# Routed expert tiles cut into quarters by expert, and both up products of the shared half tile in one bank

**Profiler page.** The page is one execution under the profiler, slowest core; times in us unless marked ns, Lnnn a source line. Parts: engine busy times, 40 slices in busy tenths (PEclk is TensorE's granted clock), DMA queues, the critical chain, the costliest instruction groups (busy, mean ns, idle before and its releaser), DMA issues.

```text
span 371.0 us, 7450 instructions; the slowest of 8 cores (364.0 to 371.0 us)
## 1 busy us (share of the span) xinstructions
PE 306.0 (82%) x3084; PEld 202.9 (55%) x3084; DVE 223.3 (60%) x397; ACT 184.9 (50%) x282; POOL 89.8 (24%) x70
## 2 busy tenths in 40 slices
PE   3686978796877596868868866979999999999996
PEld 2364444543762284435433433458967767876783
DVE  4337547754479536185877687764348497663663
ACT  2347676756587432525433652552544827535330
POOL 4063950101200552490013354000000000026400
PEclk9999899999896989896995995999999999999999
DMA  7979699205940026617000005602004644900001
GB/s 135 303 239 283 234 273 321 87 5 170 288 164 2 0 90 203 230 43 297 3 2 0 2 2 171 256 2 87 3 0 136 206 152 191 312 29 1 2 2 57
DMA packets 10130, 46.22 MB, mean 125 GB/s; under 512 B 1376, under 2 KB 1376, under 8 KB 10096
## 3 DMA queue, kind: packets, MB, share of 16 engines
q1 hardware_dynamic: 10096, 45.74, 37.9%
HBM read 45.12 MB, written 0.52 MB: 123 GB/s over the span
## 4 chain that ended last, share of the span: by engine, by line
PE 60%; DVE 20%; ACT 8%; DMA 6%; issue 4%; SPq 1%; POOL 0%; DVEq 0%; ACTq 0%
PE bank L1563 20%; PE bank L1576 10%; PE bank L758 6%; DMA sb_stage<-attn_w 6%; PE bank L1334 3%; PE bank L1378 3%; PE bank L766 3%; PE bank L1199 3%; PE bank L784 2%; DVE sb_work L990 2%; DVE sb_rowmax L966 2%; ACT sb_freg L434 1%; PE bank L1358 1%; ACT sb_work L1404 1%; PE bank L850 1%
## 5 line engine op out<-in xcount | busy, mean ns | idle before, releaser
L454 POOL TENSOR_TENSOR sb_wreg<-sb_stage,sb_wreg 128x1024 bf16<-128x1024 f32 (+1 forms) x19 | 45.1, 2382 | 156.6 <-ACT sb_wreg L432 155.9
L1563 PE MATMUL bank<-sb_yhi_reg,sb_freg 128*128 128x256 bf16 x256 | 44.9, 273 | 0.7 <-DVE sb_ylo_reg L1636 0.7
L432 ACT CAST sb_wreg<-sb_stage 128x1024 bf16<-128x1024 f32 (+1 forms) x28 | 33.9, 1230 | 12.7 <-PE bank L1576 6.4
L1563 PE MATMUL bank<-sb_ylo_reg,sb_freg 128*128 128x256 bf16 x128 | 34.9, 273 | 0.0
L758 PE MATMUL bank<-sb_yhi_reg,sb_wreg 128*128 128x256 bf16 x128 | 28.3, 314 | 7.1 <-DVE sb_wreg L443 2.4
L1563 PE MATMUL bank<-sb_yhi_reg,sb_wreg 128*128 128x256 bf16 x192 | 33.8, 273 | 0.0
L575 POOL TENSOR_TENSOR sb_rstd<-sb_var,sb_neghalf 128x1 f32<-128x1 f32 x12 | 8.1, 679 | 87.4 <-DVE sb_var L563 87.4
L1563 PEld LDWEIGHTS bank<-sb_yhi_reg,sb_freg 128*128 128x128 bf16 x256 | 25.0, 98 | 4.3 <-DVE sb_ylo_reg L1636 0.9
L1431 DVE TENSOR_REDUCE sb_rowmax<-bank 128x1 f32<-128x512 f32 x32 | 20.6, 686 | 10.8 <-PE bank L1334 10.3
L1563 PE MATMUL bank<-sb_ylo_reg,sb_wreg 128*128 128x256 bf16 x96 | 26.2, 273 | 0.0
L434 ACT ACTIVATE sb_freg<-sb_stage 128x1536 fp8e4<-128x1536 f32 x16 | 22.8, 1479 | 1.4 <-DMA sb_stage<-mlp_w 1.4
(11 more groups left out here) (185 smaller groups left out, 687.2 us busy)
## 6 DMA issues: line engine op xcount, KB each, us to landing
sb_stage<-moe_w SPq DMA_DIRECT2D x28, 768.0 KB, 6.2
sb_stage<-mlp_w SPq DMA_DIRECT2D x16, 768.0 KB, 9.4
sb_stage<-attn_w SPq DMA_DIRECT2D x16, 512.0 KB, 12.2
sb_x<-x SPq DMA_DIRECT2D x2, 256.0 KB, 2.8
sb_bias_o<-attn_bo SPq DMA_DIRECT2D x1, 512.0 KB, 15.5
sb_context<-ctx SPq DMA_DIRECT2D x1, 512.0 KB, 16.6
sb_ct<-ctx_t SPq DMA_DIRECT2D x1, 512.0 KB, 18.3
out<-sb_x SPq DMA_DIRECT2D x2, 256.0 KB, 2.1
```

The source lines that it names most:

```text
L432: nc.scalar.copy(there[0], whole).then_inc(s.hi[n], 1)
L454: nc.gpsimd.tensor_tensor(there[1], whole, there[0], ALU.subtract).then_inc(s.lo[n % SLOTS][part], 1)
L1563: ins = nc.tensor.matmul(bank[t % 2][:, 0:S], w[which][:, c, :], y[:, c, :], start=(c == 0 and k == 0), stop=(c == KC - 1 and k == 2))
```

**Timings so far.**

| what | value |
|---|---|
| median of 3 runs | 371.36 us (369.75 to 371.68) |
| the profiled execution | 372.72 us |
| its span on the slowest core (core 6) | 371.0 us |
| spans of the 8 cores | 364.0 to 371.0 us |
| PE busy | 306.0 us (82%) |
| PE weight loads | 202.9 us (55%) |
| DVE busy | 223.3 us (60%) |
| ACT busy | 184.9 us (50%) |
| POOL busy | 89.8 us (24%) |
| granted TensorE clock of core 6, mean | 0.936 |

**Reference program.**

```python
logits = xf @ gate_w.T
probs = jax.nn.softmax(logits.astype(jnp.float32), axis=-1)
topk_p, topk_i = jax.lax.top_k(probs, K)
comb = (jax.nn.one_hot(topk_i, E, dtype=jnp.float32) * topk_p[..., None]).sum(axis=1).astype(x.dtype)
h1 = jnp.einsum('nc,eic->eni', xf, w1)
h2 = jnp.einsum('nc,eic->eni', xf, w2)
h = jax.nn.silu(h1) * h2
eo = jnp.einsum('eni,eci->enc', h, w3)
y = jnp.einsum('enc,ne->nc', eo, comb).reshape(Bq, Tq, Cq)
sh = jax.nn.silu(xf @ sw1.T) * (xf @ sw2.T) @ sw3.T
return y + sh.reshape(Bq, Tq, Cq)
```

**Modification.** The hidden units of the routed experts are laid out anew: a tile holds 32 units of each of four experts, 11 tiles for experts 0 to 3 and 11 for experts 4 to 7. So two 0/1 patterns serve all 22 tiles; the step `w` makes both spread products once, before `U06`, and they stay in the two banks W. The shared half tile (tile 5) has its 64 real units of `w1` in columns 0 to 63 and its 64 of `w2` in columns 64 to 127 of one weight, so that one product of 12 matmuls in the bank H1 replaces two; SiLU reads partitions 0 to 63 and writes 64 to 127, and the hidden tile and its down product use those 64 rows. Since bank H1 of tile 5 now also holds the second factor, `up(7)` waits ahead of its first product until the hidden tile 5 is made.

```diff
--- before.py
+++ after.py
@@ -28,6 +28,9 @@
 E = 8
 EI = 352
 SHARED_TILES = -(-2 * EI // P)
+HALF_TILE = SHARED_TILES - 1
+HALF = 2 * EI - HALF_TILE * P
+EXPERT_TILES = EI // HD
 ROUTED_TILES = E * EI // P
 TILES = SHARED_TILES + ROUTED_TILES
 TILE_W = 2 * KC * P + H
@@ -163,7 +166,7 @@
     },
     "experts": {
         "PE": """
-T0 H H k0 k1 H k2 T1 H U00 U01 U02 G U03 U04 U05 D00 D01 D02 X D03 U06 U07 U08 D04 D05 U09 D06 D07 U10 U11 D08 U12
+T0 H H k0 k1 H k2 T1 H U00 U01 U02 G U03 U04 U05 D00 D01 D02 X D03 w U06 U07 U08 D04 D05 U09 D06 D07 U10 U11 D08 U12
 D09 D10 D11 U13 U14 D12 D13 U15 U16 U17 U18 D14 U19 D15 U20 D16 D17 D18 D19 U21 U22 D20 D21 U23 U24 D22 U25 D23 U26
 U27 D24 D25 D26 D27
 """.split(),
@@ -223,7 +226,7 @@
         self.ones16 = sb("ones16", [P, P], BF16)
         self.negpad = sb("negpad", [P, 2, NT, G, HD], BF16)
         self.negrow = sb("negrow", [P, 2, S], BF16)
-        self.selreg = sb("selreg", [P, ROUTED_TILES * P], BF16)
+        self.selreg = sb("selreg", [P, 2 * P], BF16)
         self.context = sb("context", [P, NT, H], F32)
         self.gw16 = sb("gw16", [P, 2, KC, E], BF16)
         self.lane = sb("lane", [P, E], F32)
@@ -540,10 +543,10 @@
     nc.gpsimd.memset(sel, 1.0).then_inc(s.zeroed, 1)
     pool.wait_ge(s.zeroed, 6)
     nc.gpsimd.affine_select(out=sel, in_=sel, compare_op=ALU.is_ge, fill=0.0, base=0,
-                            pattern=[[1, ROUTED_TILES * P]], channel_multiplier=-EI).then_inc(s.zeroed, 1)
+                            pattern=[[1, 2 * P]], channel_multiplier=-HD).then_inc(s.zeroed, 1)
     pool.wait_ge(s.zeroed, 7)
-    nc.gpsimd.affine_select(out=sel, in_=sel, compare_op=ALU.is_ge, fill=0.0, base=EI - 1,
-                            pattern=[[-1, ROUTED_TILES * P]], channel_multiplier=EI).then_inc(s.sel_ready, 1)
+    nc.gpsimd.affine_select(out=sel, in_=sel, compare_op=ALU.is_ge, fill=0.0, base=HD - 1,
+                            pattern=[[-1, 2 * P]], channel_multiplier=HD).then_inc(s.sel_ready, 1)
 
 
 BN_STEPS = 3
@@ -1508,6 +1511,16 @@
         up = w[:, 0:2 * KC * P].rearrange("p (w c n) -> p w c n", w=2, c=KC)
         return up[:, 0], up[:, 1], w[:, 2 * KC * P:]
 
+    @staticmethod
+    def rows(t):
+
+        return slice(P - HALF, P) if t == HALF_TILE else slice(0, P)
+
+    @staticmethod
+    def seconds(t):
+
+        return t + 1 - (t >= HALF_TILE)
+
 
 GATE_STEPS = 16
 
@@ -1544,20 +1557,16 @@
         w_hi, w_lo = Experts.weights(m, t, 0), Experts.weights(m, t, 1)
         if t == 0:
             pe.wait_ge(s.g_lo, NT)
-        if t == SHARED_TILES:
-            pe.wait_ge(s.comb_ready, 2)
-            pe.wait_ge(s.sel_copied, 32)
         pe.wait_ge(*converted(s, MOE0 + t // 2, t % 2))
-        for which, bank, full, freed in ((0, x.H1, s.h1_full, s.silu_done), (1, x.H2, s.h2_full, s.hid_ready)):
+        products = ((0, x.H1, s.h1_full, s.silu_done), (1, x.H2, s.h2_full, s.hid_ready))
+        if t == HALF_TILE:
+            products = products[:1]
+        for which, bank, full, freed in products:
             if t >= 2:
                 pe.wait_ge(freed, t - 1)
-            if which == 1 and t >= SHARED_TILES:
-                n = t - SHARED_TILES
-                if n >= 2:
-                    pe.wait_ge(s.scaled, n - 1)
-
-                nc.tensor.matmul(x.W[t % 2][:, 0:S], m.selreg[:, n * P:(n + 1) * P], x.comb_t, start=True, stop=True)\
-                  .then_inc(s.wide_full, 1)
+            if which == 0 and t == HALF_TILE + 2:
+
+                pe.wait_ge(s.hid_ready, HALF_TILE + 1)
             for c in range(KC):
                 for k, (w, y) in enumerate(((w_hi, m.yt_hi), (w_hi, m.yt_lo), (w_lo, m.yt_hi))):
                     ins = nc.tensor.matmul(bank[t % 2][:, 0:S], w[which][:, c, :], y[:, c, :],
@@ -1570,17 +1579,26 @@
 
             pe.wait_ge(s.g_step, 1)
         pe.wait_ge(s.hid_lo, t + 1)
+        units = Experts.rows(t)
         for i in range(NT):
             rows = slice(i * P, (i + 1) * P)
             for k, (hid, w) in enumerate(((x.h_hi, 0), (x.h_hi, 1), (x.h_lo, 0))):
-                ins = nc.tensor.matmul(x.O[i][:, :], hid[t % 4][:, rows], w3[w], start=(t == 0 and k == 0),
+                ins = nc.tensor.matmul(x.O[i][:, :], hid[t % 4][units, rows], w3[w][units, :], start=(t == 0 and k == 0),
                                        stop=(t == TILES - 1 and k == 2))
             if t == TILES - 1:
                 ins.then_inc(s.eo_full, 1)
         if t < TILES - 1:
             ins.then_inc(s.down_done, 1)
 
-    steps = {"T": turn, "G": logits, "X": turn_gates, "U": up, "D": down, "H": lambda: keep_warm(nc, m, x.H2[1]),
+    def widen():
+
+        pe.wait_ge(s.comb_ready, 2)
+        pe.wait_ge(s.sel_copied, 32)
+        for k in range(2):
+            ins = nc.tensor.matmul(x.W[k][:, 0:S], m.selreg[:, k * P:(k + 1) * P], x.comb_t, start=True, stop=True)
+        ins.then_inc(s.wide_full, 1)
+
+    steps = {"T": turn, "G": logits, "X": turn_gates, "w": widen, "U": up, "D": down, "H": lambda: keep_warm(nc, m, x.H2[1]),
              "k": lambda step: warm_in_chain(pe, nc, m, s, x.H2[1], x.norm, step)}
     for item in order("experts", "PE"):
         steps[item[0]](*whole_number(item))
@@ -1609,13 +1627,16 @@
         if t >= 2:
 
             act.wait_ge(s.hid_ready, t - 1)
-        nc.scalar.activation(x.silu[t % 2], x.H1[t % 2][:, 0:S], ACT.Silu).then_inc(s.silu_done, 1)
+        units = Experts.rows(t)
+        count = units.stop - units.start
+        nc.scalar.activation(x.silu[t % 2][units, :], x.H1[t % 2][0:count, 0:S], ACT.Silu).then_inc(s.silu_done, 1)
 
     def upper_hidden(t):
         act.wait_ge(s.hid_ready, t + 1)
         if t >= 4:
             act.wait_ge(s.down_done, t - 3)
-        nc.scalar.copy(x.h_hi[t % 4], x.hid[t % 4]).then_inc(s.hid_hi, 1)
+        units = Experts.rows(t)
+        nc.scalar.copy(x.h_hi[t % 4][units, :], x.hid[t % 4][units, :]).then_inc(s.hid_hi, 1)
 
     steps = {"T": turned, "E": gate_exponentials, "X": take_gates, "s": silu, "h": upper_hidden}
     for item in order("experts", "ACT"):
@@ -1681,19 +1702,25 @@
     def hidden(t):
         b = t % 2
         v.wait_ge(s.silu_done, t + 1)
-        scaled = x.silu[b]
+        scaled, other, units = x.silu[b], x.H2[b], Experts.rows(t)
         if t >= SHARED_TILES:
             n = t - SHARED_TILES
-            v.wait_ge(s.wide_full, n + 1)
-            nc.vector.tensor_tensor(x.gated[b], x.silu[b], x.W[b][:, 0:S], ALU.mult).then_inc(s.scaled, 1)
+            if n == 0:
+                v.wait_ge(s.wide_full, 1)
+            nc.vector.tensor_tensor(x.gated[b], x.silu[b], x.W[n // EXPERT_TILES][:, 0:S], ALU.mult).then_inc(s.scaled, 1)
             v.wait_ge(s.scaled, n + 1)
             scaled = x.gated[b]
-        v.wait_ge(s.h2_full, t + 1)
-        nc.vector.tensor_tensor(x.hid[t % 4], scaled, x.H2[b][:, 0:S], ALU.mult).then_inc(s.hid_ready, 1)
+        if t == HALF_TILE:
+            other = x.H1[b]
+        v.wait_ge(s.h2_full, Experts.seconds(t))
+        nc.vector.tensor_tensor(x.hid[t % 4][units, :], scaled[units, :], other[units, 0:S], ALU.mult)\
+          .then_inc(s.hid_ready, 1)
 
     def lower_hidden(t):
         v.wait_ge(s.hid_hi, t + 1)
-        nc.vector.tensor_tensor(x.h_lo[t % 4], x.hid[t % 4], x.h_hi[t % 4], ALU.subtract).then_inc(s.hid_lo, 1)
+        units = Experts.rows(t)
+        nc.vector.tensor_tensor(x.h_lo[t % 4][units, :], x.hid[t % 4][units, :], x.h_hi[t % 4][units, :], ALU.subtract)\
+          .then_inc(s.hid_lo, 1)
 
     def add_output(i):
         v.wait_ge(s.eo_full, i + 1)
@@ -1792,12 +1819,18 @@
 
     def hidden_rows(shared, routed):
 
-        return np.concatenate([np.pad(shared, ((0, SHARED_TILES * P - shared.shape[0]), (0, 0))), routed.reshape(-1, H)])
+        whole = HALF_TILE * P
+        half = np.pad(shared[whole:], ((P - HALF, 0), (0, 0)))
+        quarters = routed.reshape(2, E // 2, EXPERT_TILES, HD, H).transpose(0, 2, 1, 3, 4).reshape(-1, H)
+        return np.concatenate([shared[:whole], half, quarters])
 
     up1 = hidden_rows(a["L1_ffn_sw1"], a["L1_ffn_w1"])
     up2 = hidden_rows(a["L1_ffn_sw2"], a["L1_ffn_w2"])
     down = hidden_rows(a["L1_ffn_sw3"].T, a["L1_ffn_w3"].transpose(0, 2, 1))
     tiles = []
+    above = slice(HALF_TILE * P, SHARED_TILES * P - HALF)
+    below = slice(SHARED_TILES * P - HALF, SHARED_TILES * P)
+    up1[above], up1[below] = up1[below].copy(), up2[below]
     for t in range(TILES):
         at = slice(t * P, (t + 1) * P)
         tiles.append(np.concatenate([rows(up1[at].T).reshape(P, KC * P), rows(up2[at].T).reshape(P, KC * P), down[at]], 1))
```

**Estimate beforehand.** The prediction took TensorE, fully busy between 300 and 320 us, to set the expert stage's pace. It summed 371.36 - 2.18 - 1.31 + 0.15 = 368.0 us, range 366.6 to 369.4 us.

**Effect.** Run time went down by 0.72%.

The changed kernel took 370.0 us (median of 17 runs, 366.49 to 370.65). The kernel before, run beside it 17 times, took 372.19 us, not the 371.36 us of its first three runs. The ratio is 0.9928, 95% interval 0.9906 to 0.9951: by the ratio 2.7 us faster, with an interval of 1.8 to 3.5 us, where the medians lie 2.2 us apart.

A forecast was written before the change was run, and what follows sets the result against it.

The forecast's parts named there:

- Removed matmuls come off the end one for one, 2.18 + 1.31 us: Expert stage on TensorE: dropping 20 of 22 spread products saves 2.18 us, and 12 matmuls of tile 5 save 1.31 us.
- One new wait, at tile 7, of 0.1 to 0.2 us: First product of tile 7 must wait for hidden tile 5, forecast ready at 278.08 us; TensorE arrives about 277.96 us, stalling once.
- The down product of the half tile keeps its columns and so its time: Tile 5's down product on TensorE: same columns over fewer rows, so its time was assumed unchanged.
- Everything later has its slack unchanged, since both sides move together: After tile 7's wait: TensorE and its operands were taken to shift equally, so no further stall was counted.
- The base, 371.36 us: Whole-kernel time before the change, from which the forecast subtracted its gains.
- The range, 366.6 to 369.4 us: Whole changed kernel: the span given around the forecast of 368.0 us.

**Why the prediction was right in its main term and wrong in its time.**

The main cause of the measured outcome is shown. TensorE sets the pace of the expert stage, and the change takes 32 matmuls of 0.109 us off it, 3.49 us; new losses of TensorE give 0.86 us back (0.39 us ahead of tile 7, 0.21 us at the down product of the half tile, 0.21 us at that of tile 21 and 0.05 us at that of tile 18), and the expert stretch (from the first up product of the stage to the last run of down products) got 2.63 us shorter (108.17 to 105.54 us), as the whole kernel did (ratio 0.9928 of 372.19 us is 2.68 us). With the first three losses taken away the stretch came to 104.69 us, 3.48 us less than before.

- *Removed matmuls come off the end one for one, 2.18 + 1.31 us.* Right, to a few hundredths: 3.48 us came off once the three larger losses were gone. As the change stood, its parts did not keep their full worth: the two patterns alone shortened the stretch by 1.94 of 2.18 us, the half tile alone by 0.6 of 1.31 us.
- *One new wait, at tile 7, of 0.1 to 0.2 us.* Right in place and cause, too small: it cost 0.39 us, which came back when hidden tile 5 was made ahead of the conversion. TensorE got there exactly when forecast (278.19 us on the clock of the new trace, 277.96 us plus the 0.23 us by which the stage began later). Hidden tile 5 ended 0.12 us later than forecast, since VectorE's multiply over 64 rows began 0.03 us behind the end of the conversion, while over 128 rows it had begun 0.09 us ahead of it; whether the rows or the other bank that it reads do this was not tried. And from its end to the first matmul went 0.15 us, which the sum did not have.
- *The down product of the half tile keeps its columns and so its time.* Wrong, and put at nothing without a row to show it: it cost 0.21 us more with 64 rows, and with all 128 rows the loss was gone. The Trainium skill, TensorEngine Tiling (Array Packing), Key Properties, says that changing the tiling mode drains TensorE; the trace agrees, with two gaps of 0.42 us in the weight loads, one on the way to 64 rows and one on the way back, and 0.2 us lost by the matmuls.
- *Everything later has its slack unchanged, since both sides move together.* Wrong at the down product of tile 21. There VectorE's split did not end until a conversion on GpSimd had ended, and that conversion started 1.82 us after the SiLU of tile 21 in both kernels, and so a fixed time after the first product of that tile. TensorE fills that time with the rest of tiles 21 and 22 and the down product of tile 20, and two spread products (0.22 us) had been part of that filling. Before, the split ended at 344.81 us, and the weight load behind it came at 344.86 us with 0.35 us of idle time put down to the split; the matmuls lost 0.03 us. So there was no slack to keep, and the trace of the kernel before showed it. Now the loss is 0.24 us, 0.21 us of it new, and it vanished when the split was put ahead of GpSimd's conversion. The down product of tile 18 lost 0.05 us, probably in the same way; that one was not tried. The sides did not move together: the change had taken work from one of them alone.
- *The base, 371.36 us.* It was the median of three runs and 0.8 us low; over 17 runs it was 372.19 us. Of the 2.0 us between 368.0 and 370.0, 0.8 us is the base and 0.7 us the gain that was taken too large (3.34 for 2.63 us). That makes 369.5 us, which is also 372.19 x 0.9928. The last 0.5 us lies between the median of the changed kernel's runs, 370.0 us, and their mean, 369.3 us, as some of them are much shorter than the rest (366.5 to 370.7 us).
- *The range, 366.6 to 369.4 us.* No working stands behind it. The base and the gain together, 1.5 us, already lead past its end, to 369.5 us. It had no term either for the spread of the cores, of which the slowest counts. That spread arises ahead of the stage that was changed: its start lies between 247.18 and 254.63 us on the cores of one execution, and its length is the same on all to 0.07 us. In the changed kernel the shortest span is that of core 1, 361.1 us at a mean granted clock of 0.934, and the longest that of core 3, 368.6 us at 0.926.

Core 3 began the stage at 254.63 us and core 1 at 247.18 us, 7.45 us apart, and they end 7.5 us apart. Why some cores come late in an execution was not tried.

**What to carry to other kernels.**

In a stage where one engine sets the pace, as TensorE does here, the price of a removed instruction was its start-to-start spacing, and the prices added up to a few hundredths; what has to be looked for is each place where another engine's result arrives just in time, since work taken from the full engine shortens what hid it. Find those places before predicting: ask of every wait on the full engine that costs nothing yet when its operand was ready, and who held the operand up. Idle time of the weight loads with VectorE named as its releaser was such a sign here. And measure a small change by the length of its own stretch on all cores, which told 0.2 us here, where three rounds of whole runs did not tell 0.6 us.

**What the runs showed of the hardware.**

- A VectorE operation with both operands in SBUF, issued while GpSimd ran a two-operand conversion, did not end before it: it took 1.48 us when it began 1.91 us after the conversion and 2.94 us when it began 0.45 us after it, against 0.43 us with GpSimd idle. The split of the next tile did the same (1.98 us, from 344.21 us, beside a conversion that ended at 345.90 us). All three ended about 0.3 us behind the conversion (for the first two an estimate, with 3.1 us for one conversion). A multiply with one operand in a PSUM bank took 0.41 us beside the same GpSimd work. The Trainium skill, SBUF — State Buffer, Who interferes with whom, says that a VectorE instruction with two SBUF inputs contends with a GpSimd instruction that reads SBUF, and one with at most one SBUF input, outside the 2-port modes, does not; the traces agree.
- Six down products over 64 rows, between products over 128 rows, cost TensorE 0.21 us more than over 128 rows. Halving the rows of a product gained nothing.
- VectorE operations over 128 rows that did not depend on each other began 0.08 to 0.09 us before the one ahead ended (278.98 against 279.07 us). An operation over 64 rows behind one over 128 began 0.03 us after its end, and so did one over 128 rows behind one over 64 (after: 278.01 us, 281.92 us and 282.37 us). This is a reading of the traces, not an experiment.
- From the end of VectorE's multiply to the first matmul of tile 7, which waited for it: 0.15 us. At tile 21 the weight load came 0.05 us after the end of the split (342.96 to 343.01 us).
